# LayerNorm weight carried in the first token tile, and a new order of the opening operations, in an eight-core transformer block

## Chip, cores and metric

One Trainium2 chip, all 8 NeuronCores, one launch. Each core computes 128 of the 1,024 output tokens. The metric is the device time in microseconds of the slowest of the eight cores. Three runs of the kernel before gave 298.78, 299.47 and 299.55 us; the median is 299.47 us.

## What is computed

A macaron block on x of shape (2, 512, 512), in float32: half a feed-forward step, attention, half a feed-forward step.

```python
x = x + 0.5 * ffn(layernorm(x), ln_w, gate_w, up_w, down_w)
x = x + attention(layernorm(x), w_qkv, w_o)     # 32 heads, 8 key/value heads, causal, ALiBi on sqrt distance
x = x + 0.5 * ffn(layernorm(x), ln_w, gate_w, up_w, down_w)
# ffn: nx = x * rsqrt(mean(x*x) + 1e-5) * ln_w;  down_w @ (silu(gate_w @ nx) * (up_w @ nx)), inner width 1792
```

## The kernel before

Each core works on the 512 tokens of its batch in four tiles of 128 (its own 128 tokens are tile 0). It computes the first feed-forward for all 512 tokens (their keys and values are needed), then the attention and the second feed-forward for its own 128. Every operand of TensorE is split into a high part (rounded to float32r) and a low part (the rest), and each product is three matmuls: high times high, high times low, low times high (`three`, L919 to L923). ScalarE (ACT) writes high parts, VectorE (DVE) or GpSimd (POOL) the low parts.

**The stages that matter here are the first 22 us.** The four token tiles are loaded (L365 to L370 on the SyncE queue SP, tile 1 and the LayerNorm weight `lnw_col`, 4 columns of 128, on ACT's own queue, L561 and L562). Weights come as panels of 128x1024 in the order of the list `STREAM`, into five buffers `raw[0..4]`; panel ("gu", 0) comes as two halves (gate, then up). `load` (L355 to L363) makes SP wait until the buffer's earlier panel has been split.

For a tile `a` the steps are: `stats` and `aggregate` on DVE (L670, L674), the reciprocal root on POOL (`rstd_of`, L388 and L391: scale and add, then a power), `normalise` on DVE (L681, into `xn`), four transposes on TensorE (`turn`, L944), four 128x128 activations on ACT that scale by the LayerNorm weight and round (`n_high`, L493), four 128x128 operations on DVE that make the low part (`n_low`, L692). Tiles 0 and 1 are the "early" tokens, tiles 2 and 3 the "late" ones. Dummy matmuls on zeros (`warm_up`, L1139: `WARM_UP` calls ahead of `turn(0)`, between `turn(0)` and `turn(1)`, and after `turn(1)`; each call is two instructions) keep TensorE busy meanwhile.

Every engine runs its list in order; the lists are written out by hand and joined by semaphores:

- DVE: statistics of tiles 0 and 1; normalise 0; round the gate half of panel 0 (L796); normalise 1; round its up half (L799); `n_low` of 0 and 1; statistics of tile 2; low part of panel 1's up half (L808); normalise 2 and 3; `n_low` 2 and 3; low part of ("d", 0).
- POOL: `rstd_of` 0 and 1; once two tiles are normalised, low parts of panel 0's halves (L415); low part of panel 1's gate half (L419); `rstd_of` 2, then the root of tile 3 from ACT's sums (L424, L427).
- ACT: `n_high` 0 and 1; round panel 1's halves (L571, L572); tile 3's sum and sum of squares (L575 to L580); `n_high` 2 and 3; round panels ("gu", 2) and ("d", 0).
- TensorE, all on early tokens up to `turn(3)` and what follows it: for panel 0 `both` with the high rows (8 matmuls of 256 columns, gate and up in turn, L978), `both` with the low rows (8), `high_low` gate and up (4 and 4, L988); for panel 1 `high_high` gate and up (L983, 8), `both` with the low rows (8), `turn(2)`, `high_low` gate, `turn(3)`, `high_low` up; then the late tokens: `both` high (8), `both` low (8), `high_low` (8) for panel 0, and from there the steady stream of `gate_or_up(1, 0, late)`, whose first matmul is the first at L921.

Of the kernel before, what the change touches and what calls it, by code (L numbers as in the profile page):

```python
# [40 lines left out]
WARM_UP = (16, 2, 2)  # L41
# [55 lines left out]
def low_count(panel):  # L97

    mine = panel in LOW_ON_DVE
    return sum((p in LOW_ON_DVE) == mine for p in STREAM[:NUMBER[panel] + 1])  # L100
# [13 lines left out]
def macaron_program(nc, x_in, w_gu, w_d, ln_w, w_k, w_v, w_q, w_o, dist_in, out):  # L114
    ctx = ExitStack()
    with ctx:
# [21 lines left out]
        lnw_col = place("lnw_col", [P, KT], F32)  # L138
# [10 lines left out]
        row_total = place("row_total", [P, 2], F32)  # L149
        x_own = place("x_own", [P, D], F32)  # L150
# [111 lines left out]
        def vector_stats(idx):  # L262

            return idx + (idx < QT - 1)

        lnw_in, dist_in_sem, out_written = (sem(n) for n in ("lnw_in", "dist_in", "out_written"))
        ident_filled, ident_made, gate_in = (sem(n) for n in ("ident_filled", "ident_made", "gate_in"))
        second_high, second_low = sem("second_high"), sem("second_low")
        tile3_summed, tile3_mean, tile3_squared = (sem(n) for n in ("tile3_summed", "tile3_mean", "tile3_squared"))
# [68 lines left out]
        def _(sp):  # L338
# [16 lines left out]
            def load(panel):  # L355
# [4 lines left out]
                if w == RING + 1:  # L360
                    sp.wait_ge(second_low, 1)
# [3 lines left out]
            sp.dma_start(x_tile(0), x_rows[:, 0, :]).then_inc(x_in_sem[0], 16)  # L365
            sp.dma_start(raw[0][:, 0:D], w_gu[0][:, 0:D]).then_inc(gate_in, 16)
            sp.dma_start(raw[0][:, D:PANEL], w_gu[0][:, D:PANEL]).then_inc(raw_in[0], 16)
            sp.dma_start(x_tile(2), x_rows[:, 2, :]).then_inc(x_in_sem[2], 16)
            load(STREAM[1])
            sp.dma_start(x_tile(3), x_rows[:, 3, :]).then_inc(x_in_sem[3], 16)  # L370
# [12 lines left out]
        def _(pool):  # L383
# [29 lines left out]
            for m in range(2):  # L413
# [4 lines left out]
            pool.wait_ge(second_high, 1)  # L418
            pool.tensor_tensor(gu_lo[0][:, 1, 0, :, :], raw[1][:, 0:D], f(gu_hi[0][:, 1, 0, :, :]),  # L419
                               ALU.subtract).then_inc(second_low, 1)  # L420
            rstd_of(2, 1)

            pool.wait_ge(tile3_squared, 1)
            pool.tensor_scalar(spread[:, 3:4], moments[:, 3, 1:2], (1.0 + EPS) / D, EPS * EPS, ALU.mult,  # L424
                               ALU.add).then_inc(spread_done, 1)
            pool.wait_ge(spread_done, 4)
            pool.tensor_tensor(rstd[:, 3:4], spread[:, 3:4], half_power[:, 3:4], ALU.pow).then_inc(rstd_done, 1)  # L427
# [239 lines left out]
        def _(dve):  # L667
# [132 lines left out]
            dve.wait_ge(lnw_in, 16)  # L800
            n_low(0)
            n_low(1)
            dve.wait_ge(x_in_sem[2], 16)
            stats(2)
            aggregate(2)

# [572 lines left out]
```

## Time and profile before

| what | value |
|---|---|
| median of three runs | 299.47 us |
| the profiled execution's own time, slowest core | 299.93 us |
| its span from first to last instruction (core 5) | 298.2 us |
| spans of the other seven cores | 295.7 to 296.9 us |
| TensorE busy (matmul), share of the span | 292.3 us, 98% |
| VectorE, ScalarE, GpSimd busy | 134.9, 162.9, 158.0 us |
| granted TensorE clock, mean per core | 0.999 to 1.000 |

The span lies inside the time: 299.93 is 1.73 us more than 298.2. Below, a timeline row reads: start, duration (both us), engine, line, operation, what it writes and reads, shapes, how many instructions are merged (x8); in brackets how long the engine sat idle before the first of them and what ended that. The start of one row less the start of the row before it is the rate at which an engine gets through its list; durations of neighbours overlap, because engines are pipelined.

### The profile page before, as it was taken

What the parts mean: (1) busy time and instruction counts of PE and PEld (TensorE: products, weight loads), DVE (VectorE), ACT (ScalarE), POOL (GpSimd) and SP (SyncE); (2) the same over time, 40 slices, a digit from 0 to 9 for tenths busy, and PEclk for the clock granted to TensorE, in tenths of its full rate; (3) what the DMA queues carried; (4) which work ended last, traced back from release to release, by engine and by line L of the source; (5) the groups of instructions that cost most, each with busy time, mean ns of one, the idle gap of its engine ahead of it and who ended that gap; (6) DMA issues with size and microseconds to landing.
All of it is one profiled execution on the core that took longest, in us unless ns stands there. A gap on an engine that the chain in (4) does not pass through costs nothing.

```text
span 298.2 us, 4123 instructions; the slowest of 8 cores (295.7 to 298.2 us)
## 1 busy us (share of the span) xinstructions
PE 292.3 (98%) x1552; PEld 250.4 (84%) x1552; DVE 134.9 (45%) x283; ACT 162.9 (55%) x320; POOL 158.0 (53%) x89
## 2 busy tenths in 40 slices
PE   8799999999999999999999999999999999999996
PEld 8698888888888888879888888898989898878885
DVE  1856311010111113683446536367535548357663
ACT  1656333134445443245695777747865758577731
POOL 0844905366685853236098098725955274369400
PEclk9999999999999999999999999999999999999999
DMA  5954524223463644002135338460756266248900
GB/s 146 329 195 149 201 74 140 71 85 130 131 179 119 208 141 141 2 0 77 66 112 179 133 91 270 132 214 20 254 150 200 84 149 206 70 142 228 330 7 35
DMA packets 12259, 41.68 MB, mean 140 GB/s; under 512 B 1488, under 2 KB 1744, under 8 KB 12240
## 3 DMA queue, kind: packets, MB, share of 16 engines
q1 hardware_dynamic: 11952, 41.16, 44.2%
q10 hardware_dynamic: 288, 0.26, 0.3%
q8 instruction: 12, 0.20, 0.3%
q14 instruction: 7, 0.06, 0.1%
HBM read 41.16 MB, written 0.26 MB: 139 GB/s over the span
## 4 chain that ended last, share of the span: by engine, by line
PE 94%; DMA 2%; ACT 1%; DVE 1%; issue 0%; POOL 0%; ACTq 0%; POOLq 0%
PE bank L921 24%; PE bank L923 23%; PE bank L922 23%; PE bank L1090 3%; PE bank L1127 2%; PE bank L1123 2%; PE bank L1124 2%; PE bank L978 2%; DMA x_own<-x_dram 2%; PE bank L1105 1%; PE bank L1113 1%; PE bank L1049 1%; PE bank L944 1%; ACT n_hi L493 1%; PE bank L1107 1%; PE bank L929 1%
## 5 line engine op out<-in xcount | busy, mean ns | idle before, releaser
L401 POOL TENSOR_TENSOR gu_lo<-raw,gu_hi 128x1024 fp32r<-128x1024 f32 x18 | 45.1, 2512 | 45.4 <-ACT gu_hi L484 45.4
L401 POOL TENSOR_TENSOR wq_lo<-raw,wq_hi 128x1024 fp32r<-128x1024 f32 x16 | 38.6, 2428 | 37.0 <-ACT wq_hi L484 37.0
L921 PE MATMUL bank<-n_hi,gu_hi 128*128 128x512 f32 (+1 forms) x104 | 39.6, 381 | 0.0
L922 PE MATMUL bank<-n_lo,gu_hi 128*128 128x512 f32 (+1 forms) x104 | 39.6, 381 | 0.0
L923 PE MATMUL bank<-n_hi,gu_lo 128*128 128x512 f32 (+1 forms) x104 | 39.6, 381 | 0.0
L714 DVE TENSOR_TENSOR hf<-bank,silu 128x512 f32<-128x512 f32 x14 | 9.7, 691 | 65.6 <-ACT silu L504 65.6
L504 ACT ACTIVATE silu<-bank 128x512 f32<-128x512 f32 x14 | 8.4, 600 | 47.6 <-PE bank L923 46.7
L921 PE MATMUL bank<-d_hi,h_hi 128*128 128x512 f32 (+1 forms) x72 | 28.2, 392 | 0.0
L923 PE MATMUL bank<-d_hi,h_lo 128*128 128x512 f32 (+1 forms) x72 | 27.7, 384 | 0.0
L922 PE MATMUL bank<-d_lo,h_hi 128*128 128x512 f32 (+1 forms) x72 | 27.6, 384 | 0.0
L484 ACT CAST gu_hi<-raw 128x1024 fp32r<-128x1024 f32 x22 | 22.9, 1056 | 3.3 <-DMA raw<-w_gu_dram 3.3
L923 PEld LDWEIGHTS bank<-n_hi,gu_lo 128*128 128x128 f32 x104 | 19.6, 188 | 3.8
L922 PEld LDWEIGHTS bank<-n_lo,gu_hi 128*128 128x128 f32 x104 | 19.6, 188 | 3.7
L921 PEld LDWEIGHTS bank<-n_hi,gu_hi 128*128 128x128 f32 x104 | 19.6, 188 | 3.7
L541 ACT ACTIVATE scores<-scores,neg_max 128x512 f32<-128x512 f32 (+3 forms) x32 | 17.8, 561 | 6.7 <-DVE neg_max L756 6.7
L756 DVE CUSTOM_DVE_ANT_0 scores<-bank,dist 128x512 f32<-128x512 f32 (+3 forms) x32 | 14.4, 486 | 12.0 <-PE bank L923 12.0
L773 DVE TENSOR_TENSOR pt_lo<-bank,pt_hi 128x512 fp32r<-128x512 f32 (+2 forms) x24 | 13.2, 555 | 13.5 <-ACT pt_hi L550 13.3
L921 PE MATMUL bank<-wv_hi,n_hi 128*128 128x256 f32 x64 | 18.1, 283 | 0.0
L923 PE MATMUL bank<-wv_hi,n_lo 128*128 128x256 f32 x64 | 18.1, 283 | 0.0
L922 PE MATMUL bank<-wv_lo,n_hi 128*128 128x256 f32 x64 | 18.1, 283 | 0.0
L401 POOL TENSOR_TENSOR wo_lo<-raw,wo_hi 128x1024 fp32r<-128x1024 f32 x7 | 16.9, 2410 | 0.0
L484 ACT CAST wq_hi<-raw 128x1024 fp32r<-128x1024 f32 x16 | 16.2, 1067 | 0.0
(188 smaller groups left out, 748.9 us busy)
## 6 DMA issues: line engine op xcount, KB each, us to landing
raw<-w_gu_dram SPq DMA_DIRECT2D x23, 512.0 KB, 4.2
raw<-w_q_dram SPq DMA_DIRECT2D x16, 512.0 KB, 4.2
raw<-w_o_dram SPq DMA_DIRECT2D x16, 512.0 KB, 4.4
raw<-w_d_dram SPq DMA_DIRECT2D x12, 512.0 KB, 4.4
raw<-w_k_dram SPq DMA_DIRECT2D x4, 512.0 KB, 4.3
raw<-w_v_dram SPq DMA_DIRECT2D x4, 512.0 KB, 4.1
raw<-w_gu_dram SPq DMA_DIRECT2D x2, 256.0 KB, 6.7
x_others<-x_dram SPq DMA_DIRECT2D x2, 256.0 KB, 7.7
```

What stands on the lines that cost most here:

```text
L401: pool.tensor_tensor(lo, raw[w % RING][:, :], f(hi), ALU.subtract).then_inc(low_pool_done, 1)
L484: act.copy(panel_parts(panel)[0], raw[w % RING][:, :]).then_inc(high_done, 1)
L504: act.activation(silu[c % 2][:, :], ffn_g[c % 2][:, :], ACT.Silu).then_inc(silu_done, 1)
L541: act.activation(s, s, ACT.Exp, bias=neg_max[:, g % 2, t:t + 1], scale=-1.0, accum_out=row_sum[:, g % 2, t:t + 1]).then_inc(exp_done, 1)
L714: dve.tensor_tensor(hf[c % 2][:, :], ffn_u[c % 2][:, :], silu[c % 2][:, :], ALU.mult).then_inc(h_done, 1)
L756: dve.tensor_tensor_reduce(scores[g % 2][:, SCORE_AT[t]:SCORE_AT[t + 1]], s_bank[u % 2][:, 0:w], dist[:, SEQ - w:SEQ], SCALE * 2.0 ** -g, ...
L773: dve.tensor_tensor(pt_lo[g % 2][:, part], pt_bank[(3 * g + n) % 2][:, 0:PT_AT[n + 1] - PT_AT[n]], f(pt_hi[g % 2][:, part]), ALU.subtract) ...
L921: pe.matmul(dst, w_hi, m_hi, start=first, stop=False)
L922: pe.matmul(dst, w_hi, m_lo, start=False, stop=False)
L923: return pe.matmul(dst, w_lo, m_hi, start=False, stop=last)
L978: pe.matmul((ffn_g, ffn_u)[m][c][:, tokens], weights[0][:, c, m, k, :], rows[:, k, tokens], start=first and k == 0, stop=False)
L1090: ins = pe.transpose(dst[:, at * P:(at + 1) * P], scores[g % 2][:, SCORE_AT[t] + j * P:SCORE_AT[t] + (j + 1) * P], ident[:, :])
```

## The change

The host puts the LayerNorm weight as four more columns beside x (rows of 2,064 bytes instead of 2,048), so tile 0's load brings it, the separate load is gone, and ACT waits for tile 0 instead. DVE normalises tiles 0 and 1 one after the other and then rounds the gate half. Tile 3's statistics move from ACT to DVE, behind normalise 2. The low part of panel 1's gate half moves from POOL to DVE, between tile 3's statistics and normalise 3. On TensorE panel 0's gate `high_low` goes ahead of `both` with the low rows, `turn(2)` ahead of panel 1's `both` with the low rows, `turn(3)` ahead of panel 1's `high_low` gate, and the second warm-up has 4 calls instead of 2.

```diff
@@ -38,7 +38,7 @@
 FIRST_HELD = NC - HELD
-WARM_UP = (16, 2, 2)
+WARM_UP = (16, 4, 2)
 WARM_KEEP = 6
@@ -97,7 +97,7 @@
 def low_count(panel):
     mine = panel in LOW_ON_DVE
-    return sum((p in LOW_ON_DVE) == mine for p in STREAM[:NUMBER[panel] + 1])
+    return sum((p in LOW_ON_DVE) == mine for p in STREAM[:NUMBER[panel] + 1]) + (mine and NUMBER[panel] >= NUMBER["gu", 1])
 def job_list():
...
@@ -146,8 +145,8 @@
         row_sum = place("row_sum", [P, 2, QT], F32)
         row_inv = place("row_inv", [P, 2, QT], F32)
         table_warm = place("table_warm", [P, 4], F32)
-        row_total = place("row_total", [P, 2], F32)
-        x_own = place("x_own", [P, D], F32)
+        x_and_lnw = place("x_and_lnw", [P, D + KT], F32)
+        x_own, lnw_col = x_and_lnw[:, 0:D], x_and_lnw[:, D:D + KT]
         n_at = cursor[0]
         n_hi = place("n_hi", [P, KT, SEQ], F32R)
         n_lo = place("n_lo", [P, KT, SEQ], F32R)
@@ -261,12 +260,11 @@
         def vector_stats(idx):
-            return idx + (idx < QT - 1)
-
-        lnw_in, dist_in_sem, out_written = (sem(n) for n in ("lnw_in", "dist_in", "out_written"))
+            return idx + 1
+
+        dist_in_sem, out_written = (sem(n) for n in ("dist_in", "out_written"))
         ident_filled, ident_made, gate_in = (sem(n) for n in ("ident_filled", "ident_made", "gate_in"))
-        second_high, second_low = sem("second_high"), sem("second_low")
-        tile3_summed, tile3_mean, tile3_squared = (sem(n) for n in ("tile3_summed", "tile3_mean", "tile3_squared"))
+        second_high = sem("second_high")
         x_in_sem = [sem(f"x_in{a}") for a in range(QT)]
         raw_in = [sem(f"raw_in{n}") for n in range(RING)]
         high_done, low_pool_done, low_dve_done = (sem(n) for n in ("high_done", "low_pool_done", "low_dve_done"))
@@ -357,17 +355,15 @@
                 if w >= RING:
                     sp.wait_ge(*low_signal(STREAM[w - RING]))
-                if w == RING + 1:
-                    sp.wait_ge(second_low, 1)
                 sp.dma_start(raw[w % RING][:, :], source(panel)).then_inc(raw_in[w % RING], 16)
-            sp.dma_start(x_tile(0), x_rows[:, 0, :]).then_inc(x_in_sem[0], 16)
+            sp.dma_start(x_and_lnw[:, :], x_rows[:, 0, :]).then_inc(x_in_sem[0], 16)
             sp.dma_start(raw[0][:, 0:D], w_gu[0][:, 0:D]).then_inc(gate_in, 16)
             sp.dma_start(raw[0][:, D:PANEL], w_gu[0][:, D:PANEL]).then_inc(raw_in[0], 16)
-            sp.dma_start(x_tile(2), x_rows[:, 2, :]).then_inc(x_in_sem[2], 16)
+            sp.dma_start(x_tile(2), x_rows[:, 2, 0:D]).then_inc(x_in_sem[2], 16)
             load(STREAM[1])
-            sp.dma_start(x_tile(3), x_rows[:, 3, :]).then_inc(x_in_sem[3], 16)
+            sp.dma_start(x_tile(3), x_rows[:, 3, 0:D]).then_inc(x_in_sem[3], 16)
             for panel in STREAM[2:RING]:
                 load(panel)
             sp.dma_start(dist[:, :], dist_in).then_inc(dist_in_sem, 16)
@@ -415,16 +411,8 @@
                 ins = pool.tensor_tensor(gu_lo[0][:, 0, m, :, :], raw[0][:, m * D:(m + 1) * D], f(gu_hi[0][:, 0, m, :, :]),
                                          ALU.subtract)
                 ins.then_inc(*((low_pool_done, 1) if m else (first_low, 1)))
-            pool.wait_ge(second_high, 1)
-            pool.tensor_tensor(gu_lo[0][:, 1, 0, :, :], raw[1][:, 0:D], f(gu_hi[0][:, 1, 0, :, :]),
-                               ALU.subtract).then_inc(second_low, 1)
             rstd_of(2, 1)
-
-            pool.wait_ge(tile3_squared, 1)
-            pool.tensor_scalar(spread[:, 3:4], moments[:, 3, 1:2], (1.0 + EPS) / D, EPS * EPS, ALU.mult,
-                               ALU.add).then_inc(spread_done, 1)
-            pool.wait_ge(spread_done, 4)
-            pool.tensor_tensor(rstd[:, 3:4], spread[:, 3:4], half_power[:, 3:4], ALU.pow).then_inc(rstd_done, 1)
+            rstd_of(3, 1)
             for panel in FFN1_START[2:]:
                 low(panel)
             for panels in FFN1_STEP:
@@ -558,27 +546,18 @@
                 act.wait_ge(t2_done, s + 1)
                 act.copy(h2_hi[s % 2][:, :], pt_bank[s % 2][:, 0:2 * P]).then_inc(h2_hi_done, 1)
-            act.dma_start(x_tile(1), x_rows[:, 1, :]).then_inc(x_in_sem[1], 16)
-            act.dma_start(lnw_col[:, :], ln_w).then_inc(lnw_in, 16)
+            act.dma_start(x_tile(1), x_rows[:, 1, 0:D]).then_inc(x_in_sem[1], 16)
             act.wait_ge(power_set, 1)
             act.activation(table_warm[:, 0:1], half_power[:, 0:1], ACT.Silu).then_inc(table_loaded, 1)
-            act.wait_ge(lnw_in, 16)
+            act.wait_ge(x_in_sem[0], 16)
             n_high(0)
             n_high(1)
             act.wait_ge(raw_in[1], 16)
             act.copy(gu_hi[0][:, 1, 0, :, :], raw[1][:, 0:D]).then_inc(second_high, 1)
             act.copy(gu_hi[0][:, 1, 1, :, :], raw[1][:, D:PANEL]).then_inc(high_done, 1)
-            act.wait_ge(x_in_sem[3], 16)
-            act.activation(xc[0][:, :], x_tile(3), ACT.Copy, accum_out=row_total[:, 0:1]).then_inc(tile3_summed, 1)
-            act.wait_ge(tile3_summed, 1)
-            act.activation(row_total[:, 1:2], row_total[:, 0:1], ACT.Copy, scale=-1.0 / D).then_inc(tile3_mean, 1)
-            act.activation(moments[:, 3, 0:1], row_total[:, 0:1], ACT.Copy, scale=1.0 / D).then_inc(tile3_mean, 1)
-            act.wait_ge(tile3_mean, 2)
-            act.activation(xc[0][:, :], x_tile(3), ACT.Square, bias=row_total[:, 1:2],
-                           accum_out=moments[:, 3, 1:2]).then_inc(tile3_squared, 1)
             n_high(2)
             n_high(3)
             high(("gu", 2))
@@ -791,25 +770,28 @@
                 dve.wait_ge(x_in_sem[a], 16)
                 stats(a)
                 aggregate(a)
-            normalise(0)
+            for a in range(2):
+                normalise(a)
             dve.wait_ge(gate_in, 16)
             dve.tensor_copy(gu_hi[0][:, 0, 0, :, :], raw[0][:, 0:D]).then_inc(first_high, 1)
-            normalise(1)
             dve.wait_ge(raw_in[0], 16)
             dve.tensor_copy(gu_hi[0][:, 0, 1, :, :], raw[0][:, D:PANEL]).then_inc(first_high, 1)
-            dve.wait_ge(lnw_in, 16)
             n_low(0)
             n_low(1)
-            dve.wait_ge(x_in_sem[2], 16)
-            stats(2)
-            aggregate(2)
-
+            for a in range(2, QT):
+                dve.wait_ge(x_in_sem[a], 16)
+                stats(a)
+                aggregate(a)
+                if a == 2:
+                    normalise(2)
+
+            dve.wait_ge(second_high, 1)
+            dve.tensor_tensor(gu_lo[0][:, 1, 0, :, :], raw[1][:, 0:D], f(gu_hi[0][:, 1, 0, :, :]),
+                              ALU.subtract).then_inc(low_dve_done, 1)
+            normalise(3)
             dve.wait_ge(high_done, 1)
             dve.tensor_tensor(gu_lo[0][:, 1, 1, :, :], raw[1][:, D:PANEL], f(gu_hi[0][:, 1, 1, :, :]),
                               ALU.subtract).then_inc(low_dve_done, 1)
-            normalise(2)
-            dve.wait_ge(x_in_sem[3], 16)
-            normalise(3)
             n_low(2)
             n_low(3)
             low(("d", 0))
@@ -969,24 +951,24 @@
                                 k == KT - 1)
                 return ins
-            def both(c, weights, rows, tokens, rows_in=None, first=False):
+            def both(c, weights, rows, tokens, rows_in=None, first=False, last=(False, False)):
                 for k in range(KT):
                     if rows_in is not None:
                         rows_in(k)
                     for m in range(2):
                         pe.matmul((ffn_g, ffn_u)[m][c][:, tokens], weights[0][:, c, m, k, :], rows[:, k, tokens],
-                                  start=first and k == 0, stop=False)
+                                  start=first and k == 0, stop=last[m] and k == KT - 1)
             def high_high(c, m, tokens):
                 for k in range(KT):
                     pe.matmul((ffn_g, ffn_u)[m][c][:, tokens], gu_hi[0][:, c, m, k, :], n_hi[:, k, tokens], start=k == 0,
                               stop=False)
-            def high_low(c, m, tokens):
+            def high_low(c, m, tokens, last=True):
                 for k in range(KT):
                     ins = pe.matmul((ffn_g, ffn_u)[m][c][:, tokens], gu_lo[0][:, c, m, k, :], n_hi[:, k, tokens],
-                                    start=False, stop=k == KT - 1)
+                                    start=False, stop=last and k == KT - 1)
                 return ins
             def gate_up(c):
@@ -1153,9 +1135,9 @@
             pe.wait_ge(first_high, 2)
             both(0, gu_hi, n_hi, early, lambda k: rows_ready(n_hi_done, 1, k), first=True)
-            both(0, gu_hi, n_lo, early, lambda k: rows_ready(n_lo_done, 1, k))
             pe.wait_ge(first_low, 1)
-            high_low(0, 0, early)
+            high_low(0, 0, early, False)
+            both(0, gu_hi, n_lo, early, lambda k: rows_ready(n_lo_done, 1, k), last=(True, False))
             ready(("gu", 0))
             high_low(0, 1, early)
@@ -1164,11 +1146,11 @@
             high_high(1, 0, early)
             pe.wait_ge(high_done, 1)
             high_high(1, 1, early)
+            turn(2)
             both(1, gu_hi, n_lo, early)
-            turn(2)
-            pe.wait_ge(second_low, 1)
+            turn(3)
+            pe.wait_ge(low_dve_done, 1)
             high_low(1, 0, early)
-            turn(3)
             ready(("gu", 1))
             high_low(1, 1, early)
...
@@ -1346,7 +1328,7 @@
     cols = [w.reshape(NC, P, KT, P).transpose(0, 3, 2, 1) for w in (gate, up)]
     w_gu = np.ascontiguousarray(np.stack(cols, axis=2)).reshape(NC, P, PANEL)
     w_d = np.ascontiguousarray(down.T.reshape(NPAIR, 2, P, D).transpose(0, 2, 1, 3)).reshape(NPAIR, P, PANEL)
-    ln_w = np.ascontiguousarray(np.asarray(L0_ffn_ln_w).reshape(KT, P).T)
+    ln_w = np.tile(np.asarray(L0_ffn_ln_w).reshape(KT, P).T, (QT, 1))
     qkv = np.asarray(L0_attn_w_qkv)
     nq = NG * GH * P
     wq = qkv[:, :nq].reshape(2, 2, P, NG, GH * P).transpose(3, 0, 2, 1, 4)
@@ -1357,13 +1339,13 @@
     w_v = np.ascontiguousarray(wv).reshape(NG // 2, P, PANEL)
     wo = np.asarray(L0_attn_w_o).reshape(2 * NG, 2, P, D).transpose(0, 2, 1, 3)
     w_o = np.ascontiguousarray(wo).reshape(2 * NG, P, PANEL)
-    shared = {"w_gu": w_gu, "w_d": w_d, "ln_w": ln_w, "w_k": w_k, "w_v": w_v, "w_q": w_q, "w_o": w_o}
+    shared = {"w_gu": w_gu, "w_d": w_d, "w_k": w_k, "w_v": w_v, "w_q": w_q, "w_o": w_o}
     order = [core_tokens(j) for j in range(SHARES)]
     tables = [distance_table(j) for j in range(SHARES)]
     maps = []
     for core in range(CORES):
         b, j = divmod(core, SHARES)
-        arrays = dict(shared, x=np.ascontiguousarray(x[b][order[j]]), dist=tables[j])
+        arrays = dict(shared, x=np.concatenate([x[b][order[j]], ln_w], axis=1), dist=tables[j])
         maps.append({f"{n}_dram": arrays[n] for n in _INS})
     nc = bacc.Bacc("TRN2", target_bir_lowering=False, num_devices=1)
```

## Rows read from the trace of the kernel before

**Rows 1.** Spans of two of the eight cores.
```profile
core 3: 296.9 us, clock 0.999
core 5: 298.2 us, clock 1.000
```
**Rows 2.** TensorE timeline, first matmul at L921, of core 3 (first row), core 5 (second).
```profile
20.60 0.28 PE L921 MATMUL bank<-n_hi,gu_hi 128*128 128x256 f32 x1
...
21.90 0.28 PE L921 MATMUL bank<-n_hi,gu_hi 128*128 128x256 f32 x1
```
**Rows 3.** Issues to landing (last number, us) of loads, core 5.
```profile
x_own<-x_dram SPq DMA_DIRECT2D x1, 256.0 KB, 5.7
lnw_col<-ln_w_dram ACTq DMA_DIRECT2D x1, 2.0 KB, 6.7
```
**Rows 4.** The same view of core 3.
```profile
x_own<-x_dram SPq DMA_DIRECT2D x1, 256.0 KB, 3.7
```
**Rows 5.** VectorE timeline of core 5.
```profile
7.21 0.18 DVE L674 BATCH_NORM_AGGREGATE moments<-stat 128x2 f32<-128x6 f32 x1
...
8.44 0.55 DVE L681 TENSOR_SCALAR xn<-x_own,moments,rstd 128x512 f32<-128x512 f32 x1 [0.25 <-POOL rstd L391]
8.90 0.42 DVE L796 CAST gu_hi<-raw 128x512 fp32r<-128x512 f32 x1
9.43 0.55 DVE L681 TENSOR_SCALAR xn<-x_others,moments,rstd 128x512 f32<-128x512 f32 x1
...
11.14 2.16 DVE L692 SCALAR_TENSOR_TENSOR n_lo<-bank,lnw_col,n_hi 128x128 fp32r<-128x128 f32 x8 [0.83 <-ACT n_hi L493]
13.21 0.69 DVE L670 BATCH_NORM_STATS2 stat<-x_others 128x6 f32<-128x512 f32 x1
13.93 0.18 DVE L674 BATCH_NORM_AGGREGATE moments<-stat 128x2 f32<-128x6 f32 x1
...
15.41 0.55 DVE L681 TENSOR_SCALAR xn<-x_others,moments,rstd 128x512 f32<-128x512 f32 x1 [0.72 <-POOL rstd L391]
...
18.38 2.17 DVE L692 SCALAR_TENSOR_TENSOR n_lo<-bank,lnw_col,n_hi 128x128 fp32r<-128x128 f32 x8 [1.38 <-ACT n_hi L493]
```
**Rows 6.** GpSimd timeline of core 5, the scale-and-add of tiles 0 and 2.
```profile
7.57 0.19 POOL L388 TENSOR_SCALAR spread<-moments 128x1 f32<-128x1 f32 x1 [6.17 <-DVE moments L674]
...
14.21 0.54 POOL L388 TENSOR_SCALAR spread<-moments 128x1 f32<-128x1 f32 x1 [0.27 <-DVE moments L674]
```
**Rows 7.** TensorE timeline of core 5.
```profile
9.13 0.63 PE L944 MATMUL bank<-ident,xn 128*128 128x128 f32 x4 [1.54 <-DVE xn L681]
9.60 0.61 PE L1139 MATMUL bank<-q_first 128*128 128x128 f32 x4
10.04 0.65 PE L944 MATMUL bank<-ident,xn 128*128 128x128 f32 x4
...
11.41 1.19 PE L978 MATMUL bank<-n_hi,gu_hi 128*128 128x256 f32 x8 [0.28 <-ACT n_hi L493]
12.58 1.28 PE L978 MATMUL bank<-n_lo,gu_hi 128*128 128x256 f32 x8
...
17.48 0.60 PE L944 MATMUL bank<-ident,xn 128*128 128x128 f32 x4
17.83 0.71 PE L988 MATMUL bank<-n_hi,gu_lo 128*128 128x256 f32 x4
...
20.95 1.12 PE L988 MATMUL bank<-n_hi,gu_lo 128*128 128x256 f32 x8
```
**Rows 8.** ScalarE timeline of core 5.
```profile
9.86 2.19 ACT L493 ACTIVATE n_hi<-bank,lnw_col 128x128 fp32r<-128x128 f32 x8 [6.65 <-PE bank L944]
...
17.20 2.19 ACT L493 ACTIVATE n_hi<-bank,lnw_col 128x128 fp32r<-128x128 f32 x8 [2.32 <-PE bank L944]
```
**Rows 9.** VectorE (first row) and GpSimd (second) timelines of core 3.
```profile
8.77 0.89 DVE L799 CAST gu_hi<-raw 128x512 fp32r<-128x512 f32 x1 [0.74 <-DMA raw<-w_gu_dram]
...
8.11 1.27 POOL L415 TENSOR_TENSOR gu_lo<-raw,gu_hi 128x512 fp32r<-128x512 f32 x1 [0.66 <-DVE xn L681]
```

More of the change, by code:

```diff
@@ L111, with macaron_program @@
 JOB, JOBS = job_list()
-def macaron_program(nc, x_in, w_gu, w_d, ln_w, w_k, w_v, w_q, w_o, dist_in, out):
+def macaron_program(nc, x_in, w_gu, w_d, w_k, w_v, w_q, w_o, dist_in, out):
     ctx = ExitStack()
@@ L137, in macaron_program @@
         dist = place("dist", [P, SEQ], F32)
-        lnw_col = place("lnw_col", [P, KT], F32)
         NLN = 2 * QT + 1
@@ L1316, in _ @@
             down2(NPAIR - 1)
-_INS = ["x", "w_gu", "w_d", "ln_w", "w_k", "w_v", "w_q", "w_o", "dist"]
+_INS = ["x", "w_gu", "w_d", "w_k", "w_v", "w_q", "w_o", "dist"]
 def core_tokens(share):
```

## The prediction

> **What bounds the kernel now.** I read the spans of the cores first, then on each core the first matmul of the steady stream (the first at L921), then the loads, then the engines' timelines up to that matmul.
>
> The span of core 5 is 298.2 us and its stream starts at 21.90; core 3 has 296.9 and 20.60 [rows 1, 2]. The rest is 276.3 us on both. So behind the stream's start nothing differs between a core that starts early and one that starts late; TensorE runs through, and the time is the stream's start on the latest core plus a constant. The change touches nothing behind it that I find on the path, so the whole question is how far it moves that start, S.
>
> Why core 5 is latest stands in the loads: its `x_own` takes 5.7 us from issue to landing, core 3's 3.7 [rows 3, 4]. Its LayerNorm weight takes 6.7 us and so lands near 7.9, but ACT's first `n_high` begins only at 9.86, released by the transposes [rows 8]: the small load holds nothing up there.
>
> From there to S, in core 5's numbers: `n_low` of tiles 0 and 1 from 11.14, tile 2's statistics at 13.21 (call this point T), S at 21.90, which is T + 8.69 [rows 5, 2]. DVE goes on without a gap from `n_low` to T, and T hangs on the transposes of tile 0, so on tile 0's landing. Behind T the bound of before is TensorE's own list: tile 2 and tile 3 are normalised before their transposes come up, and `turn(3)` at 17.48 starts with no idle time in front [rows 7].
>
> **The change, part by part.** I build the new order from gaps between starts in core 5's timelines.
>
> *Weight in tile 0's load.* One load of 2 KB goes, tile 0's rows grow by 16 bytes in 2,048 (0.8%), and rows of tiles 1 to 3 start 2,064 bytes apart. No row shows such a load. Bounds from the nearest rows: at best tile 0 on the late core lands as on core 3, 2.0 us earlier, though only 1.3 us of that would count before core 3 is the latest [rows 1, 3, 4]; at worst a core that now lands at 3.7 lands at 5.7, which is 0.7 us beyond today's worst when put beside the gap of the spans (2.0 less 1.3). I take 0, because bytes and issue stay nearly the same, and keep both ends. The issue of the small load on ACT's queue costs nothing either way: ACT idles for 6.65 us ahead of its first `n_high` [rows 8].
>
> *Normalise 1 ahead of the gate half's rounding.* Normalise 1 starts at 9.43 with the rounding (8.90) between it and normalise 0 (8.44) [rows 5]. The distance from one normalise to the next operation is 0.46 us, so the old slot would allow 8.90, but the tile's root comes only after tile 0's on POOL, so little is won, at most 0.07 us and I take 0. The gate half is then rounded at 9.89, the up half about 0.4 us later, both ended by 10.8, before TensorE wants them at 11.41 [rows 7]. What hides the delay is ACT's `n_high`. On core 3 the cover is gone: there the up half's rounding took 0.89 us instead of 0.42, starting at 8.77, as POOL was on the gate half's low part from 8.11 to 9.38 [rows 9, 5]. With the gate half rounded later POOL starts about 0.26 us later and the up half ends so much later. That moves T on core 3 by 0.26 us; core 3 still is the earlier one.
>
> The Trainium skill, page "SBUF — State Buffer", section "Who interferes with whom", says that VectorE and GpSimd share a pair of ports and that whoever starts second waits until the first has finished. By it the 0.26 us is paid in full; by an even sharing of speed about half. Core 3's row speaks for the page.
>
> *Two more warm-up calls.* Four instructions took from 9.60 to 10.04, 0.11 us each [rows 7]; four more move `turn(1)` from 10.04 to about 10.48. ACT needs tile 1's first two transposes for its fifth activation, at 9.86 + 4 x 0.26 = 10.9; they would be there at about 11.0 (10.48, one more transpose, then the 0.73 us from `turn(0)` at 9.13 to 9.86 less two transposes). Cost 0.1 us on T, bounds 0 and 0.44.
>
> *`high_low` ahead of `both` low on panel 0.* TensorE no longer waits for the low rows (12.58 against 11.41 + 8 x 0.12 = 12.37 [rows 7]); about 0.2 us is won there. It is worth nothing if TensorE has to wait for `turn(2)` next, and it has to:
>
> *`turn(2)` and `turn(3)` earlier, tile 3's statistics and panel 1's low gate half on DVE.* From T' (the new T) DVE runs, in this order:
> - statistics to aggregate 0.72 (13.21 to 13.93 [rows 5]);
> - aggregate to normalise 2 1.23 (7.21 to 8.44, where no subtraction runs beside POOL);
> - normalise to the next operation, tile 3's statistics, 0.46;
> - statistics to aggregate 0.72;
> - aggregate to normalise 3 1.48 (13.93 to 15.41: there as in the new order a subtraction of 128x512 sits between, and POOL's scale-and-add takes 0.54 us instead of 0.19 [rows 6]);
> - normalise to transposes 0.69 (8.44 to 9.13 [rows 5, 7]).
>
> So `turn(2)` is at T' + 2.64 and `turn(3)` at T' + 5.30. TensorE would be ready for `turn(2)` at about 15.4 (32 matmuls of 0.12 us from 11.51) and waits 0.55 us, then for `turn(3)` at T' + 2.64 + 0.36 + 0.96 = T' + 3.96, and waits 1.3 us. Behind `turn(3)` stand panel 1's `high_low` (8 matmuls) and 24 for the late tokens:
> - `turn(3)` to `high_low` 0.35 (17.48 to 17.83), 8 matmuls 0.95 (20.95 to 21.90 [rows 7, 2]): late high rows from T' + 6.60;
> - the low rows want `n_low` 3: `turn(3)` to `n_high` 0.73, `n_high` to `n_low` 1.18 (17.20 to 18.38 [rows 8, 5]), `n_low` to its matmul 0.40 (fifth operation of the 11.14 row at 12.18, matmul at 12.58): T' + 7.61, beside T' + 7.56 by TensorE's own work;
> - paced by `n_low` at 0.26 us per pair, 1.02; the last 8 matmuls 0.95.
>
> S is T' + 9.58 instead of T + 8.69: 0.89 us later. The new order asks for the tiles earlier and DVE delivers tile 3 later: its statistics ran on ACT beside DVE's work, and now stand in DVE's list behind normalise 2, with a subtraction behind them.
>
> *Queues.* SP's second refill of a raw buffer (a down panel) now waits for DVE's subtraction at about T' + 5.7, near 19, instead of 14.7; it is wanted near 29 and loads take 4 to 10 us, so nothing. POOL loses one subtraction and two small operations, with idle time behind them.
>
> **Sum**: 0.89 + 0.1 = 1.0 us, with 0 for the loads. Against the profiled execution, 299.93 us (span 298.2 and 1.73 around it), that gives 300.9. That execution lies 0.46 us above the median of the runs; against the median, 299.47 + 1.0 = 300.5 us. A difference within 0.3% (0.9 us) is about what a measurement of this kernel can't tell from none, so the forecast lies just beyond that line.
>
> **Rivals.**
> 1. *Tile 0 lands sooner on the latest core* (not slower). If the small load's packets are what holds up `x_own` on core 5, the latest core becomes one like core 3: minus 1.3 us on the spans, less 0.26 for the up half's rounding there, plus 1.0. For: core 5 is slow in both loads [rows 3]. Against: core 3 has the same small load and lands at 3.7. Counted on the median, which has part of this lateness (0.46 less than the profiled run), the time is about 299.6. It decides once the landing gains over 1.0 us.
> 2. *DVE's chain doesn't bind.* If tile 3's root comes while TensorE still has early work, S falls to TensorE's list: no waits, 0.5 us saved, 299.0. For: TensorE has 40 matmuls before `turn(3)`. Against: the sum above has them done 1.3 us before the tile, on every core, since all gaps hang on T.
> 3. *Longer rows land later.* If rows that are 16 bytes over 2,048 and start at odd places move more slowly, tile 0 lands perhaps 0.2 to 0.4 us later (a tenth to a fifth of the 2.0 us between two cores' landings), or falls into the slow landing on more cores (0.7 more): 300.8 to 301.2. The Trainium skill, page "DMA: Bandwidth & Descriptors", section "How a descriptor splits into AXI transactions", has reads cut at 256-byte boundaries with a part left over; by it a row of 2,064 bytes takes 9 or 10 pieces instead of 8. No run here shows it yet.
>
> **Numbers.** The forecast has 0.60 (300.1 to 300.9), rival 1 0.13, rival 2 0.10, rival 3 0.17. Predicted time 300.5 us. The range 299.5 to 301.2 leaves out rival 2, and the far ends of the load's bounds. Slower by over 0.3% is above 300.4: two thirds of the first case and all of the third, 0.57. Within 0.3%: the rest of the first, rival 1, most of rival 2, 0.37. Faster: 0.06, rivals 1 and 2 together.
>
> **What would show it.** In the changed profile TensorE idles in front of `turn(2)` by 0.4 to 0.7 us and of `turn(3)` by 1.1 to 1.5 us, both released by DVE's normalise; normalise 2 starts 1.9 to 2.0 us and normalise 3 4.5 to 4.7 us behind tile 2's statistics; S less T' is 9.5 to 9.7; the wait for low rows at panel 0 is gone; span less S is still 276.3. I am wrong if S less T' stays under 9, if `turn(3)` starts with no idle time, or if landings of tile 0 shift by more than 0.5 us on most cores.

## The result, and the profile after

The changed kernel takes 300.28 us (median of 16 runs, 299.66 to 301.45) against 299.47 us (16 runs of the kernel before): ratio 1.0026, 95% interval 1.0014 to 1.0038. It is slower by 0.8 us. 300.5 us was forecast.

In each of the 13 profiled executions here the core whose first statistics start last has the longest span (in e11 it shares it with three others). The time of the slowest core therefore depends on the latest of eight landings, and beside the time I use the mean of all cores' spans over the runs: 297.47 us changed (16 runs) and 296.86 us before, 0.61 us more. The 296.86 us is from 26 runs of the kernel before that were made beside the first experiments; the spans of the 16 runs above are not on record. Eleven executions, of five of the kernels here, took 319 to 340 us at a lower granted clock on some cores; every median, ratio and mean span in this text leaves them out.

The profiled execution of the changed kernel took 299.74 us. Its slowest core, from the view of the cores:

```profile
core 2: 297.9 us, clock 1.000
```

VectorE's timeline of that core, from the first normalise to the last (L660 is `normalise`, L649 and L653 the statistics, L776 the rounding of panel 0's gate half, L671 `n_low`, L789 the subtraction of panel 1's gate half):

```profile
7.50 0.55 DVE L660 TENSOR_SCALAR xn<-x_and_lnw,moments,rstd 128x512 f32<-128x512 f32 x1 [0.25 <-POOL rstd L387]
8.49 0.55 DVE L660 TENSOR_SCALAR xn<-x_others,moments,rstd 128x512 f32<-128x512 f32 x1 [0.45 <-POOL rstd L387]
8.96 0.42 DVE L776 CAST gu_hi<-raw 128x512 fp32r<-128x512 f32 x1
...
10.10 2.16 DVE L671 SCALAR_TENSOR_TENSOR n_lo<-bank,x_and_lnw,n_hi 128x128 fp32r<-128x128 f32 x8 [0.39 <-ACT n_hi L481]
12.18 0.69 DVE L649 BATCH_NORM_STATS2 stat<-x_others 128x6 f32<-128x512 f32 x1
12.90 0.18 DVE L653 BATCH_NORM_AGGREGATE moments<-stat 128x2 f32<-128x6 f32 x1
14.02 0.55 DVE L660 TENSOR_SCALAR xn<-x_others,moments,rstd 128x512 f32<-128x512 f32 x1 [0.94 <-POOL rstd L387]
14.48 0.68 DVE L649 BATCH_NORM_STATS2 stat<-x_others 128x6 f32<-128x512 f32 x1
15.20 0.18 DVE L653 BATCH_NORM_AGGREGATE moments<-stat 128x2 f32<-128x6 f32 x1
15.30 0.66 DVE L789 TENSOR_TENSOR gu_lo<-raw,gu_hi 128x512 fp32r<-128x512 f32 x1
16.68 0.55 DVE L660 TENSOR_SCALAR xn<-x_others,moments,rstd 128x512 f32<-128x512 f32 x1 [0.72 <-POOL rstd L387]
```

TensorE's timeline of the same core (L926 is `turn`, L1121 the dummy matmuls, L960 `both`, L970 `high_low`, L965 `high_high`, L903 the first matmul of the steady stream):

```profile
8.20 0.63 PE L926 MATMUL bank<-ident,xn 128*128 128x128 f32 x4 [1.69 <-DVE xn L660]
8.66 1.06 PE L1121 MATMUL bank<-q_first 128*128 128x128 f32 x8
9.56 0.60 PE L926 MATMUL bank<-ident,xn 128*128 128x128 f32 x4
9.99 0.61 PE L1121 MATMUL bank<-q_first 128*128 128x128 f32 x4
10.49 1.18 PE L960 MATMUL bank<-n_hi,gu_hi 128*128 128x256 f32 x8
...
13.42 1.12 PE L965 MATMUL bank<-n_hi,gu_hi 128*128 128x256 f32 x8
14.62 0.66 PE L926 MATMUL bank<-ident,xn 128*128 128x128 f32 x4
15.04 1.19 PE L960 MATMUL bank<-n_lo,gu_hi 128*128 128x256 f32 x8
17.29 0.66 PE L926 MATMUL bank<-ident,xn 128*128 128x128 f32 x4 [1.06 <-DVE xn L660]
17.70 1.20 PE L970 MATMUL bank<-n_hi,gu_lo 128*128 128x256 f32 x8
...
21.63 0.28 PE L903 MATMUL bank<-n_hi,gu_hi 128*128 128x256 f32 x1
```

Three things are to be seen. Normalise 2 comes 0.94 us after VectorE ran dry, and only behind it do tile 3's statistics start, at 14.48. `turn(3)` starts with 1.06 us of idle time in front, released by VectorE; in [rows 7] it had none. And the stream starts at T + 9.45 (T is tile 2's statistics, 12.18; S is 21.63) instead of T + 8.69 [rows 2, 5]. All eight cores of the changed kernel have S between T + 9.43 and T + 9.47. Span less S is 297.9 - 21.63 = 276.3 us, as before; over all cores of both kernels it is 276.1 to 276.5.

One piece ahead of T also changed. With A for the start of the first `n_high` (8.93 here), T is A + 3.25 on six cores, against A + 3.35 on six cores before; but it is A + 4.14 on cores 1 and 7. There the up half of panel 0 lands late. Core 7, GpSimd:

```profile
8.04 1.27 POOL L411 TENSOR_TENSOR gu_lo<-raw,gu_hi 128x512 fp32r<-128x512 f32 x1 [1.06 <-DVE gu_hi L776]
```

Core 7, VectorE:

```profile
7.01 0.55 DVE L660 TENSOR_SCALAR xn<-x_others,moments,rstd 128x512 f32<-128x512 f32 x1 [0.45 <-POOL rstd L387]
7.48 0.42 DVE L776 CAST gu_hi<-raw 128x512 fp32r<-128x512 f32 x1
8.50 1.09 DVE L778 CAST gu_hi<-raw 128x512 fp32r<-128x512 f32 x1 [0.61 <-DMA raw<-w_gu_dram]
```

The rounding that takes 0.42 us ends at 9.59, 0.28 us behind the end of GpSimd's operation at 9.31. It is the stall of [rows 9], one step later because GpSimd started later.

### The profile page after: what moved, and what is told of

It reads as the page before. It is cut to its first block, busy times and chain, and to the rows that moved or that the text cites. A ratio compares the mean times of both kernels' runs of the same rounds, so it can differ in the third digit from the quotient of the medians.

```text
span 297.9 us, 4124 instructions; the slowest of 8 cores (296.8 to 297.9 us)
## 1 busy us (share of the span) xinstructions
PE 291.2 (98%) x1556; PEld 249.5 (84%) x1556; DVE 140.7 (47%) x286; ACT 160.6 (54%) x314; POOL 156.7 (53%) x88
## 4 chain that ended last, share of the span: by engine, by line
PE 93%; DVE 3%; DMA 2%; POOL 1%; ACT 1%; issue 0%; ACTq 0%; POOLq 0%
PE bank L903 24%; PE bank L905 23%; PE bank L904 23%; PE bank L1072 3%; PE bank L1105 2%; PE bank L1109 2%; PE bank L1106 2%; DMA x_and_lnw<-x_dram 2%; PE bank L1087 1%; PE bank L1095 1%; PE bank L1031 1%; PE bank L926 1%; PE bank L1089 1%; PE bank L911 1%; DVE n_lo L671 1%; PE bank L960 1%
## 5 line engine op out<-in xcount | busy, mean ns | idle before, releaser
L397 POOL TENSOR_TENSOR gu_lo<-raw,gu_hi 128x1024 fp32r<-128x1024 f32 x18 | 45.7, 2544 | 44.1 <-ACT gu_hi L472 44.1
L903 PE MATMUL bank<-n_hi,gu_hi 128*128 128x512 f32 (+1 forms) x104 | 39.6, 381 | 0.0
L903 PE MATMUL bank<-d_hi,h_hi 128*128 128x512 f32 (+1 forms) x72 | 28.2, 392 | 0.0
L903 PEld LDWEIGHTS bank<-n_hi,gu_hi 128*128 128x128 f32 x104 | 19.6, 188 | 3.7
L747 DVE TENSOR_SCALAR scores<-scores,row_inv 128x512 f32<-128x512 f32 (+3 forms) x32 | 19.3, 660 | 0.3
L903 PE MATMUL bank<-wv_hi,n_hi 128*128 128x256 f32 x64 | 18.1, 284 | 0.0
```

What stands on the lines that cost most here:

```text
L397: pool.tensor_tensor(lo, raw[w % RING][:, :], f(hi), ALU.subtract).then_inc(low_pool_done, 1)
L747: dve.tensor_scalar(s, s, row_inv[:, g % 2, t:t + 1], None, ALU.mult).then_inc(probs_ready, 1)
L903: pe.matmul(dst, w_hi, m_hi, start=first, stop=False)
```

## The experiments

"Mean span" is the mean over all cores and runs of a kernel, and "undisturbed" are cores on which no late load holds the chain up; S, T and A are read on each core of the profiled execution. The kernel before has mean spans of 296.86, 296.82 and 296.87 us beside the three groups of runs.

| kernel | median us | ratio to before, 95% | mean span | S - T, undisturbed cores |
|---|---|---|---|---|
| changed | 300.28 | 1.0026 (1.0014 to 1.0038) | 297.47 | 9.45 |
| e1, statistics 3 first | 299.13 | 0.9996 (0.9980 to 1.0013) | 296.33 | 8.19 |
| e2, low gate half on GpSimd | 300.25 | 1.0037 (1.0024 to 1.0051) | 297.63 | 9.38 |
| e3, before + load | 299.29 | 0.9986 (0.9970 to 1.0002) | 296.86 | 8.67 |
| e4, before + TensorE order | 299.40 | 1.0002 (0.9986 to 1.0018) | 296.85 | 8.56 |
| e5, statistics twice | 301.14 | 1.0057 (1.0036 to 1.0079) | 298.04 | 10.05 |
| e6, wait filled | 300.61 | 1.0046 (1.0027 to 1.0066) | 297.57 | 9.45 |
| e7, e1 + gate half between | 299.15 | 0.9992 (0.9977 to 1.0006) | 296.27 | 8.19 |
| e9, e1 + two warm-up calls | 299.07 | 0.9993 (0.9979 to 1.0007) | 296.28 | 8.19 |
| e10, statistics 3 on ScalarE | 299.37 | 0.9985 (0.9973 to 0.9998) | 296.62 | 8.19 |
| e11, e7 + statistics 2 between | 299.04 | 0.9976 (0.9963 to 0.9989) | 296.41 | 9.42, T 1.03 earlier |
| e12, e1 + separate load | 299.27 | 0.9988 (0.9978 to 0.9999) | 296.24 | 8.19 |

### e1: only the place of tile 3's statistics

```diff
                 aggregate(a)
-                if a == 2:
-                    normalise(2)
+            normalise(2)
```

> The changed kernel with one edit: tile 3's statistics and aggregate ahead of normalise 2 instead of behind it. T is the start of tile 2's statistics on VectorE, S the first matmul of the steady stream. VectorE-chain theory: the gap of 1.12 us in which VectorE waits for tile 2's root takes the statistics, turn(3) comes as soon as TensorE is through with panel 1's low rows (about T + 3.8 instead of T + 5.11), S is about T + 8.2 instead of T + 9.45, and the time falls 1.2 us below the changed kernel, ratio to the kernel before about 0.998 to 0.999. Load theory (longer rows land later and that is the whole loss): nothing changes, ratio 1.0026. TensorE-order theory (the transposes and high_low in their new places cost by themselves): S stays over T + 8.9, ratio 1.001 or more.

VectorE's timeline of core 5, the slowest:

```profile
12.42 0.68 DVE L649 BATCH_NORM_STATS2 stat<-x_others 128x6 f32<-128x512 f32 x1
13.14 0.18 DVE L653 BATCH_NORM_AGGREGATE moments<-stat 128x2 f32<-128x6 f32 x1
13.23 0.66 DVE L649 BATCH_NORM_STATS2 stat<-x_others 128x6 f32<-128x512 f32 x1
13.93 0.18 DVE L653 BATCH_NORM_AGGREGATE moments<-stat 128x2 f32<-128x6 f32 x1
14.26 0.55 DVE L660 TENSOR_SCALAR xn<-x_others,moments,rstd 128x512 f32<-128x512 f32 x1 [0.15 <-POOL rstd L387]
14.72 0.69 DVE L788 TENSOR_TENSOR gu_lo<-raw,gu_hi 128x512 fp32r<-128x512 f32 x1
15.33 0.55 DVE L660 TENSOR_SCALAR xn<-x_others,moments,rstd 128x512 f32<-128x512 f32 x1
```

Normalise 2 still starts at T + 1.84 (14.26 - 12.42); the statistics fill the time in which VectorE waited for the root. Normalise 3 moves from T + 4.50 to T + 2.91, and S from T + 9.45 to T + 8.19. The mean span falls by 1.14 us. One pair of instructions exchanged undoes the whole loss and more: S - T is 0.5 us less than in the kernel before. The ratio of the times, 0.9996, is above the 0.998 to 0.999 expected, although the mean span is 0.53 us below the kernel before. The slowest core has delays of its own: core 5 here has span less S of 277.1 us, the other seven 276.0 to 276.3. Near 275 us ScalarE waited 4.12 us for a weight panel on it, and TensorE then idled 0.52 us at 277.06; I did not follow the rest.

### e5 and e6: longer on VectorE, longer on TensorE

```diff
+                if a == 3:
+                    dve.bn_stats(stat6[:, 2 * QT, :], x_tile(3))
                 stats(a)
```

> The changed kernel with one more 128x512 statistics instruction in front of tile 3's statistics; its result is not used. VectorE-chain theory: turn(3) moves from T + 5.11 to T + 5.8 and S from T + 9.45 to about T + 10.15 (0.66 to 0.72 us), the mean span of the cores rises by as much. If TensorE's own order sets the end, the 1.06 us of idle time before turn(3) is not real slack and S moves by less than 0.2 us.

```diff
             both(1, gu_hi, n_lo, early)
+            for _ in range(4):
+                pe.matmul(bank[3][:, 0:P], q_first[:, :], q_first[:, :], start=True, stop=True)
             turn(3)
```

> The changed kernel with 4 more calls of dummy matmuls (8 instructions, about 0.9 us) on TensorE between panel 1's low rows and turn(3), into the bank that turn(3) overwrites. VectorE-chain theory: they lie in the idle 1.06 us, turn(3) stays at T + 5.11 and S at T + 9.45, the time is that of the changed kernel. TensorE-order theory: S moves by 0.9 us.

One more statistics instruction moved S - T by 0.60 us on every core and the mean span by 0.57. It adds 0.61 us, not 0.69, since two of them in a row overlap. TensorE's timeline of core 7 of e6, where 8 dummy instructions at L1152 stand in the gap:

```profile
15.35 1.20 PE L960 MATMUL bank<-n_lo,gu_hi 128*128 128x256 f32 x8
16.39 1.06 PE L1152 MATMUL bank<-q_first 128*128 128x128 f32 x8
17.60 0.66 PE L926 MATMUL bank<-ident,xn 128*128 128x128 f32 x4 [0.15 <-DVE xn L660]
```

The idle time falls from 1.06 to 0.15 us and `turn(3)` stays at T + 5.11 (T is 12.49), S at T + 9.45. So 0.9 us of matmuls there is free on S, while 0.6 us more on VectorE is paid in full. The medians of these two are of 5 and 6 runs; e6's median is 0.3 us over the changed kernel's, but the intervals of the two ratios overlap (1.0027 to 1.0066 and 1.0014 to 1.0038), and its mean span is 0.10 us over.

### e10: tile 3's statistics on ScalarE again

```diff
-            for a in range(2, QT):
-                dve.wait_ge(x_in_sem[a], 16)
-                stats(a)
-                aggregate(a)
-                if a == 2:
-                    normalise(2)
+            dve.wait_ge(x_in_sem[2], 16)
+            stats(2)
+            aggregate(2)
+            normalise(2)
...
+            act.activation(xc[0][:, :], x_tile(3), ACT.Square, bias=row_total[:, 1:2],
+                           accum_out=moments[:, 3, 1:2]).then_inc(tile3_squared, 1)
...
```

> The changed kernel with tile 3's statistics on ScalarE again, as in the kernel before; all else as changed. VectorE-chain theory: normalise 2 at T + 1.84 as in the changed kernel, normalise 3 at T + 2.9 to 3.2, turn(3) at T + 3.8 to 4.0, S about T + 8.2: mean span about 1.2 us under the changed kernel's 297.5 and near e1's 296.3. If the loss came from the subtraction on VectorE or from TensorE's order, S stays above T + 9.

Normalise 3 starts at T + 2.91 on five cores, S is T + 8.19 there; on three cores normalise 3 is at T + 3.5 to 3.8 and S at T + 8.4 to 8.7. On those three ScalarE finishes the statistics late (core 0: at 14.03, 1.46 us ahead of normalise 3). The mean span is 0.85 us below the changed kernel's, less than the 1.2 expected. The subtraction on VectorE, TensorE's order and the merged load are all still in this kernel, so none of them makes the loss by itself.

The slowest core of this execution, core 1 with 299.5 us, shows a second way to be late. Its tile 0 lands last of all (statistics from 7.03), and TensorE, on that core:

```profile
9.69 1.09 PE L939 MATMUL bank<-ident,xn 128*128 128x128 f32 x4 [2.35 <-DVE xn L674]
10.56 1.92 PE L1134 MATMUL bank<-q_first 128*128 128x128 f32 x8
```

Eight dummy matmuls take 1.92 us instead of 1.06. The granted clock is 0.89 from 8 to 10 us, 0.50 from 10 to 12 (1.2 GHz, the lower of its two levels), 0.76 from 12 to 14 and 1.00 before and after. A comes 3.85 us behind the first statistics instead of 3.38, and T at A + 3.77 instead of A + 3.25: about 1.0 us lost.

### e2: the subtraction back on GpSimd, a miss

```diff
...
+            pool.wait_ge(second_high, 1)
+            pool.tensor_tensor(gu_lo[0][:, 1, 0, :, :], raw[1][:, 0:D], f(gu_hi[0][:, 1, 0, :, :]),
+                               ALU.subtract).then_inc(second_low, 1)
...
-            dve.wait_ge(second_high, 1)
-            dve.tensor_tensor(gu_lo[0][:, 1, 0, :, :], raw[1][:, 0:D], f(gu_hi[0][:, 1, 0, :, :]),
-                              ALU.subtract).then_inc(low_dve_done, 1)
```

> The changed kernel with panel 1's low gate half back on GpSimd behind panel 0's. VectorE-chain theory: aggregate to normalise 3 falls from 1.48 to 1.12 us as no subtraction holds GpSimd's scale-and-add, turn(3) at T + 4.75, S at T + 9.1; time 0.36 us below the changed kernel, ratio 1.001 to 1.002. Load theory: ratio 1.0026 as before. A theory that the subtraction is hidden in the wait for the root: S stays at T + 9.45.

GpSimd's timeline of core 7, the slowest:

```profile
12.28 1.31 POOL L417 TENSOR_TENSOR gu_lo<-raw,gu_hi 128x512 fp32r<-128x512 f32 x1
13.67 0.19 POOL L386 TENSOR_SCALAR spread<-moments 128x1 f32<-128x1 f32 x1
13.95 0.55 POOL L389 TENSOR_TENSOR rstd<-spread,half_power 128x1 f32<-128x1 f32 x1
15.98 0.19 POOL L386 TENSOR_SCALAR spread<-moments 128x1 f32<-128x1 f32 x1 [1.49 <-DVE moments L658]
```

The expected gain is there: normalise 2 to normalise 3 takes 2.32 us instead of 2.66, and tile 3's scale-and-add 0.19 instead of 0.54. But tile 2's root, whose input is ready at 13.31 (T + 0.90), waits until 13.59 for GpSimd's subtraction, and normalise 2 starts at T + 2.12, on the early cores at T + 2.25 to 2.60. S ends at T + 9.38 to 9.86, and the mean span is 0.16 us above the changed kernel's. Moving this subtraction to VectorE gave 0.28 us on normalise 2 and cost 0.34 on normalise 3 on the cores with S at T + 9.38, which is a loss of 0.07 us on S; on the early cores it gave up to 0.41 us on S. It is the one part of the reordering that seems to have earned something, 0.16 us of mean span, little more than the noise with 5 runs of e2.

### e4: TensorE's new order alone

Edit: the hunks of the change for `both`, `high_low`, `turn(2)` and `turn(3)`, in the kernel before.

> The kernel before with only TensorE's new order (gate high_low ahead of panel 0's low rows, turn(2) and turn(3) one step earlier); tile 3's statistics stay on ScalarE. VectorE-chain theory: normalise 2 and 3 start at T + 2.20 and T + 3.25 as in the kernel before, turn(2) at T + 2.9, turn(3) at about T + 4.2, S at T + 8.5 to 8.6; ratio 0.999 to 1.000. TensorE-order theory: S over T + 9, ratio 1.001 to 1.003.

Where tile 2's root is in time (core 4: normalise 2 at T + 2.21) S is T + 8.56 as expected. On six of the other cores it is T + 8.76 to 9.43. Core 2, TensorE:

```profile
14.78 0.66 PE L944 MATMUL bank<-ident,xn 128*128 128x128 f32 x4 [1.56 <-DVE xn L681]
```

Its tile 2 is late because GpSimd makes the root behind panel 1's low half, which waits for that panel's load; the old order had 8 matmuls to cover this. On the mean of cores the order neither gains nor loses: 296.85 us against 296.86.

### e3 and e12: the load alone, and e1 without it

Edit of e3: the hunks of the change for the load, in the kernel before. Edit of e12: the reverse, in e1.

> The kernel before with only the LayerNorm weight moved into tile 0's rows; every list of instructions else as before. VectorE-chain theory: S stays at T + 8.69, ratio 1.000 within 0.001, landings of tile 0 between 3.0 and 5.0 us as in both kernels. Load theory: tile 0 lands 0.3 us or more later on most cores, ratio 1.001 to 1.003. Small-load theory (the small load held tile 0 up on the latest core): the latest core lands sooner, ratio 0.997 to 0.999.

> The kernel of e1 with the LayerNorm weight loaded by itself on ScalarE's queue, as in the kernel before. If the merged load is what brought T from n_high start + 3.35 to + 3.25: T - A returns to 3.35, mean span 0.1 us above e1's 296.3. If it came with the order of VectorE's list: T - A stays 3.25. Small-load theory: the spans of the cores scatter more, as in the kernel before against e3 (standard deviation 0.64 against 0.43 us).

Mean spans: e3 296.86 against 296.86 for the kernel before, e12 296.24 against 296.33 for e1. The longer rows cost nothing that shows, and there is no sign that the small load holds tile 0 up: tile 0 lands in 3.2 to 4.9 us in e3, 3.1 to 5.2 in e12. The ratio of e3, 0.9986, would leave room for a gain on the slowest core, but e12 with two loads (0.9988) is not above e1 with one (0.9996). That the cores scatter less with one load was seen in e3 (standard deviation 0.43 us against 0.64) and not in e12 against e1 (0.55 against 0.64, the wrong way round), so I don't believe it.

One small thing is steady: T is A + 3.25 with the merged load and A + 3.35 with two, on every core that nothing else delays (before, e4 and e12 have 3.35, changed, e1, e3 and the rest except e11 3.25). The mean spans don't show it: e3's is that of the kernel before, and e12's is 0.09 us below e1's, where 0.1 above was expected.

### e7 and e9: the gate half's place, the warm-up calls

```diff
-            for a in range(2):
-                normalise(a)
+            normalise(0)
             dve.wait_ge(gate_in, 16)
             dve.tensor_copy(gu_hi[0][:, 0, 0, :, :], raw[0][:, 0:D]).then_inc(first_high, 1)
+            normalise(1)
```

> The kernel of e1 with the gate half rounded between normalise 0 and normalise 1, as in the kernel before. Port theory (the up half's rounding waits out GpSimd's low part where the up half lands late, which cost cores 1 and 7 of the changed kernel 0.9 us on T): T less the start of n_high never exceeds 3.75 instead of 4.14, normalise 1 starts at most 0.1 us later, mean span 0 to 0.2 us under e1's. If the new place pays (the gate half lands late on some cores and no longer holds up normalise 1): mean span above e1's by 0.1 us or more.

```diff
-WARM_UP = (16, 4, 2)
+WARM_UP = (16, 2, 2)
```

> The kernel of e1 with 2 warm-up calls between turn(0) and turn(1) instead of 4. The prediction's term: T less the start of n_high falls by 0.1 us, mean span 0.1 us lower. If the calls are hidden: T less the start of n_high stays 3.25 and the time is e1's.

The first edit is e7's, the second e9's, both against e1. e7's mean span is 0.05 us below e1's and T - A reaches 4.01 on core 2 and 3.74 on core 0: which core loses is moved about, not removed, and the port theory's bound of 3.75 is broken once. The two places can't be told apart. In e9 T - A is 3.25 on seven cores and 3.26 on one, as with four calls: the calls are hidden, not 0.1 us.

### e11: tile 2's statistics between the two `n_low`

```diff
             n_low(0)
+            dve.wait_ge(x_in_sem[2], 16)
+            stats(2)
+            aggregate(2)
             n_low(1)
-            for a in range(2, QT):
-                dve.wait_ge(x_in_sem[a], 16)
-                stats(a)
-                aggregate(a)
+            dve.wait_ge(x_in_sem[3], 16)
+            stats(3)
+            aggregate(3)
             normalise(2)
```

> The kernel of e7 with tile 2's statistics between n_low 0 and n_low 1. If VectorE's chain from n_low 1 to tile 2's statistics is still the bound: S moves 0.2 to 0.5 us nearer to the start of n_high (e1: 11.44 us behind it), mean span 0.2 us or more under e7's 296.3. If TensorE's own list is the bound by now, or tile 2 lands too late: no change or a loss, since the low rows of panel 0 come 0.8 us later.

T moves to A + 2.22, yet S is A + 11.64 on seven cores, 0.2 us behind e1's A + 11.44. On core 4 it is A + 12.58: VectorE waits 1.10 us for tile 3 to land, and normalise 2, which needs only tile 2, stands behind that wait. TensorE's timeline of core 1:

```profile
12.44 1.28 PE L961 MATMUL bank<-n_lo,gu_hi 128*128 128x256 f32 x8 [0.18 <-DVE n_lo L671]
...
15.00 0.60 PE L927 MATMUL bank<-ident,xn 128*128 128x128 f32 x4
15.36 1.20 PE L961 MATMUL bank<-n_lo,gu_hi 128*128 128x256 f32 x8
16.39 0.60 PE L927 MATMUL bank<-ident,xn 128*128 128x128 f32 x4
```

Both transposes now start without a wait on the undisturbed cores. By these rows TensorE's own list is the bound, with the late low rows of panel 0 in it (12.44, 0.18 us idle in front). By ratio (0.9976, below 1 with its whole interval) it is the fastest kernel of the study; by mean span (296.41) it is not better than e1, e7, e9 and e12 (296.24 to 296.33), and 0.17 us above e12, which ran beside it. All five are 0.5 to 0.6 us of mean span below the kernel before and 1.1 to 1.2 below the changed one. By the time of the slowest core the whole interval is below 1 for e10, e11 and e12 only.

## Why the prediction was right, and where not

- **The bound.** Span less S is 276.1 to 276.5 us on every core of both kernels, and the mean spans rise and fall with S - T (e1, e5, e10). Right for these two kernels; in the experiments one core each of e1, e4 and e11 has 276.9 to 277.1, and e1's is its slowest.
- **VectorE's chain behind T.** Forecast S - T 9.58, measured 9.45. Two terms were too large. Normalise to transposes was 0.69 us in the sum and is 0.61 (16.68 to 17.29). Aggregate to normalise 2 was 1.23 us, taken from tile 0's row, and is 1.12 (12.90 to 14.02). GpSimd's scale-and-add starts 0.18 us behind the aggregate's end with tile 0 [rows 5, 6] and 0.09 with tile 2 here; with tile 0 VectorE runs the next tile's statistics meanwhile, with tile 2 it idles. Aggregate to normalise 3 was 1.48 us, exactly as taken. Behind `turn(3)` the sum was 0.06 us too small (4.28 us taken, 4.34 measured; `turn(3)` to `high_low` takes 0.41 us here, not 0.35), which hid part of the error. e5, e6, e1 and e10 show the chain as the cause, and that tile 3's statistics behind normalise 2 are the piece of it that costs.
- **The waits of TensorE.** `turn(3)`: forecast 1.1 to 1.5 us idle, the row says 1.06. `turn(2)`: forecast 0.4 to 0.7, measured 0.24 (13.42 + 0.96 to 14.62), since T came 0.2 us earlier behind A than I had it and the transposes 0.2 us earlier behind T (2.44 against 2.64).
- **The signs given.** Normalise 3 at T + 4.50 is within 4.5 to 4.7; normalise 2 at T + 1.84 and S at T + 9.45 lie just under 1.9 to 2.0 and 9.5 to 9.7. The wait for the low rows of panel 0 is gone. None of the three signs of being wrong came: S less T is over 9, `turn(3)` has idle time, and tile 0's landing differs by over 0.5 us on three cores, not on most.
- **The terms ahead of T.** Forecast plus 0.1 us for the warm-up calls; e9 shows 0. Instead T came 0.1 us sooner, with the merged load (e3, e12). This step was wrong in sign, by 0.2 us, and is most of the difference between 1.0 us forecast and 0.76 - 0.10 = 0.66 us by the rows of undisturbed cores; 0.61 us is measured on the mean span, 0.8 on the median. That the median comes nearer to 1.0 is luck: its interval is 0.4 to 1.1 us.
- **The up half's rounding** behind GpSimd was forecast at 0.26 us on a core like 3. The stall is there, but longer: 0.89 us on T on two cores, against 0.39 on two cores before. GpSimd starts not 0.26 but 0.41 us later, because in the new order it waits for the rounding behind normalise 1: on core 7 it starts 1.03 us behind normalise 1 (8.04 - 7.01), in the trace before 0.62 us behind it. On both cores tile 0 had landed early, and they did not set the time.
- **The loads at 0.** Right by e3. Rivals 1 and 3 find no support in e3 and e12: neither did tile 0 land sooner without the small load, nor later with longer rows. By the rule of the Trainium skill, page "DMA: Bandwidth & Descriptors", section "How a descriptor splits into AXI transactions", a row costs one or two pieces more; no run here shows a difference of time from it.
- **Rival 2**, the chain does not bind, falls by e6.
- **The chances.** The likeliest outcome by my numbers, slower by over 0.3%, was not what came: 0.26% is within it, with an interval that reaches to 0.38%. The forecast lay 0.1 us above the line and the sum was 0.2 to 0.4 us too large.

## What to carry to other kernels

Before an operation is moved into another engine's list, look for that engine's idle time and put it there: tile 3's statistics cost 1.26 us of the stream's start behind normalise 2 and nothing in front of it, where VectorE waited for a root from GpSimd. The new place has a price where the operation's own input can be late: in e11's core 4 it made normalise 2 wait for tile 3. Taking a consumer (the transposes) earlier gains only if the producer's chain gets shorter too; add that chain up from the last common point, start to start. When the metric is the slowest of eight cores and each has its own luck with the first load, the mean span over all cores and runs tells 0.1 to 0.2 us apart where the median of the slowest doesn't.

## What I had not expected of the hardware

T - A is 3.35 us with the weight in a tile and load of its own and 3.25 us with it beside tile 0, though the activations that lead up to it run at the same pace (six in 1.67 and 1.66 us). VectorE's first `n_low` starts 1.27 us behind the first `n_high` in e12 and 1.17 in e3 (core 0 of each, 8.71 - 7.44 and 9.71 - 8.54). With two loads VectorE has one more wait in its list, met long before, and the operand lies elsewhere; which of the two makes the 0.1 us was not tried.

One core can lose about 1.0 us to the granted clock in the opening, as core 1 of e10 did after 2.35 us of idle TensorE in front of `turn(0)`. Core 7 of e9 idled 2.48 us at the same place, from 6.44 to 8.92 where core 1 of e10 idled from 7.33 to 9.69, and kept 1.00; what tells the two apart is open. Eight of the 200 runs with recorded clocks, four of them of the kernel before, have one core at a mean clock of 0.994. It is the slowest core each time, and the time is 300.28 to 301.31 us. So the upper end of such a comparison is in part this event and not the change.
